# An adaLN transformer block: two-part fp32r stacks for half of the attention scores

**Profile.** One profiled execution on the slowest core, in us unless ns is written; L12 is line 12 of the kernel. 1 busy time (PEld: TensorE's weight loads), 2 busy tenths in 40 slices (PEclk: granted clock), 3 DMA queues, 4 the chain that ended last, 5 costly groups with the idle time before them and its releaser, 6 DMA issues.

```text
span 162.5 us, 4477 instructions
## 1 busy us (share of the span) xinstructions
PE 152.8 (94%) x1934; PEld 129.1 (79%) x1934; DVE 118.5 (73%) x222; ACT 92.9 (57%) x149; POOL 88.4 (54%) x94
## 2 busy tenths in 40 slices
PE   6889999999996999999999999989999999999991
PEld 2567675887784578798999899976778999999990
DVE  1459797999789998999961997736533585776744
ACT  3117999789212797524673415688871475855810
POOL 5234279309999757000999400498794304875551
PEclk9999996999999999999999999999999999999999
DMA  4999940250000000000000000000200001000101
GB/s 132 378 391 413 372 157 4 34 232 2 4 0 4 0 4 0 4 0 0 4 0 2 4 0 4 0 4 0 67 2 6 0 4 64 0 0 4 65 0 65
DMA packets 6091, 9.86 MB, mean 61 GB/s; under 512 B 820, under 2 KB 4788, under 8 KB 5688
## 3 DMA queue, kind: packets, MB, share of 16 engines
q1 hardware_dynamic: 5512, 9.50, 16.5%
q10 hardware_dynamic: 560, 0.07, 0.3%
HBM read 8.52 MB, written 1.06 MB: 59 GB/s over the span
## 4 chain that ended last, share of the span: by engine, by line
PE 83%; DVE 8%; ACT 3%; DMA 3%; issue 1%; SPq 0%; DVEq 0%
PE PS L1467 18%; PE PS L1366 9%; PE PS L1485 7%; DVE nparts L874 6%; PE PS L1437 6%; PE PS L1411 5%; PE PS L1384 5%; PE PS L1374 4%; PE PS L1457 3%; PE PS L1345 3%; DMA wmod_sb<-in_wmod 3%; PE PS L1322 2%; PE PS L1392 2%; PE PS L1495 2%; PE PS L1445 2%; ACT probs L517 2%
## 5 line engine op out<-in xcount | busy, mean ns | idle before, releaser
L874 DVE TENSOR_REDUCE nparts<-PS 128x6 f32<-128x768 f32 x32 | 29.0, 949 | 4.5 <-PE PS L1392 4.5
L1467 PE MATMUL PS<-h2p,wguT 128*128 128x256 f32 x240 | 31.0, 286 | 0.0
L1467 PEld LDWEIGHTS PS<-h2p,wguT 128*128 128x128 f32 x240 | 29.5, 191 | 0.3
L517 ACT ACTIVATE probs<-PS 128x768 f32<-128x768 f32 x32 | 24.0, 821 | 4.3 <-PE PS L1420 3.8
L296 POOL TENSOR_TENSOR wg<-wpr,gate 128x512 f32<-128x512 f32 x4 | 9.7, 2434 | 20.3 <-PE PS L1457 13.7
L291 POOL TENSOR_SCALAR_AFFINE_SELECT probs<-probs 128x1024 f32<-128x1024 f32 x12 | 15.1, 1270 | 3.7 <-ACT probs L517 3.7
L312 POOL TENSOR_TENSOR hsq<-hsq 128x512 f32<-128x512 f32 x11 | 15.0, 1366 | 2.7 <-ACT hsq L547 2.4
L533 ACT ACTIVATE sg<-PS 128x512 f32<-128x512 f32 x15 | 8.8, 590 | 13.0 <-PE PS L1467 13.0
L1366 PE MATMUL PS<-hT,wqk 128*128 128x256 f32 x64 | 15.2, 385 | 0.7 <-ACT hT L486 0.7
L242 POOL TENSOR_TENSOR hp<-hb,hp 128x512 fp32r<-128x512 f32 (+1 forms) x7 | 8.8, 1257 | 12.1 <-ACT hp L542 12.0
L921 DVE TENSOR_TENSOR hb<-sg,PS 128x512 f32<-128x512 f32 x15 | 10.2, 684 | 5.3 <-ACT sg L533 5.0
(11 more groups left out here) (132 smaller groups left out, 321.2 us busy)
## 6 DMA issues: line engine op xcount, KB each, us to landing
wraw<-in_w_gate_up SPq DMA_DIRECT2D x2, 1024.0 KB, 11.4
xs<-in_x SPq DMA_DIRECT2D x4, 256.0 KB, 6.3
wmod_sb<-in_wmod SPq DMA_DIRECT2D x1, 1024.0 KB, 10.6
wraw<-in_w_down SPq DMA_DIRECT2D x1, 1024.0 KB, 16.6
gate<-gates SPq DMA_DIRECT2D x1, 1024.0 KB, 5.1
out_x<-ob SPq DMA_DIRECT2D x8, 128.0 KB, 1.8
wmod_sb<-in_wmod SPq DMA_DIRECT2D x1, 512.0 KB, 4.3
wqk<-in_w_attn SPq DMA_DIRECT2D x1, 512.0 KB, 5.8
```

The lines of the kernel that those rows point to most:

```text
L517: return nc.scalar.activation(probs[:, u, 2 * h:2 * h + 2, :], two_banks(at)[:, :, 0:HW], ACT.Exp, scale=SCALE)
L874: return nc.vector.tensor_reduce(nparts[b % 2][:, u, 2 * h:2 * h + 2, 0:3], two_banks(at)[:, :, 0:HW].rearrange("p a (k n) -> p a k n", n= ...
L1467: last = mm(bank(at + g)[:, i * T:(i + 1) * T], wguT[:, n % CT, col:col + P], h2p[:, n // CT, n % CT, :], start=(n == 0), stop=(n == 2 * C ...
```

**Old kernel.**

| what | value |
|---|---|
| time, median of 2 runs | 165.38 us (164.42 to 166.34) |
| profiled execution: time, span | 164.26 us, 162.5 us |
| TensorE busy | 152.8 us (94%), 1934 matmuls |
| VectorE busy | 118.5 us (73%) |
| ScalarE busy | 92.9 us (57%) |
| GpSimd busy | 88.4 us (54%) |
| chain that ended last | TensorE 83%, VectorE 8%, ScalarE 3%, DMA 3% |
| mean granted TensorE clock | 0.989 |

**Task.**

```python
h = layernorm(x) * (1 + ca) + sa                 # sa, ca, ga, sb, cb, gb from silu(c) @ wmod
q, k, v = split(h @ w_attn + b_attn)             # 16 heads of 16 channels
att = softmax(where(causal, q @ k.T / 4, -inf))
x = x + ga * ((att @ v) @ w_proj + b_proj)
h = layernorm(x) * (1 + cb) + sb
g, u = split(h @ ternary(w_gate_up).T)           # groups of 64 share one scale
h = rms_norm(silu(g) * u)
x = x + gb * (h @ ternary(w_proj).T)
```

**Change tried.** Batches 0 and 1 keep their f32 scores. For batches 2 and 3, q and k are split into a high and a low fp32r part. The columns of q and k in `w_attn` are reordered, so that the two heads of a group of 32 rows alternate row by row. For each parity e the rows of head e hold the high part of q, and the other rows the low part, put there by a DMA between partitions; the same rows of k hold one part of k twice. Each f32 product becomes two fp32r products that add up in PSUM. `plus_weights` now writes bf16, and ScalarE widens the result to fp32r. The transfer for the first modulation is cut in two, and fillers (`keep_warm`, 512 columns of bf16) are put into the opening (between the groups of the modulation and behind the first `turn_x`) and, 3, 4 and 2 at a time, ahead of three calls of scores. The lists of calls of all engines are put in another order, with other PSUM banks and some calls on another engine.

```diff
+WHOLE = (0, 1)
+            q_stack.append(sb(f"q_stack{i}", [P, CT, 2, T], F32R))
+            k_stack.append(sb(f"k_stack{i}", [P, CT, 2, 2, T], F32R))
+        q_low = sb("q_low", [P, CT, T], F32R)
+        stacked = [[[sem(f"stacked{b}_{t}_{e}") for e in range(2)] for t in range(CT)] for b in range(B)]
...
             def load_wmod(i):
-                cols = slice(0, 2 * C) if i == 0 else slice(2 * C, 6 * C)
+                cols = (slice(0, C), slice(2 * C, 6 * C), slice(C, 2 * C))[i]
...
+            def stack_heads(b, t, e):
+                own, other = slice(e, P, 2), slice(1 - e, P, 2)
+                sp.dma_start(q_stack[b % 2][other, t, e, :].bitcast(F32), q_low[own, t, :].bitcast(F32)).then_inc(stacked[b][t][e], 16)
+                sp.dma_start(k_stack[b % 2][other, t, :, e, :].bitcast(F32),
+                             k_stack[b % 2][own, t, :, e, :].bitcast(F32)).then_inc(stacked[b][t][e], 16)
...
+            sp.wait_ge(heads_low_done, 1)
+            stack_heads(2, 0, 0)
+            stack_heads(2, 0, 1)
...
+            def heads_high(b, t, at):        # ScalarE; the last of the four calls on VectorE
+                src = bank(at)
+                nc.scalar.activation(q_stack[b % 2][:, t, :, :], twice(src[:, 0:T]), ACT.Identity, bias=q_bias(t))
+                return nc.scalar.activation(k_stack[b % 2][:, t, 0, :, :], twice(src[:, T:2 * T]), ACT.Identity, bias=k_bias(t))
+            def widened(i):                  # ScalarE
+                dst = wguT[:, i, :] if i < CT else wdnT[:, :, :].rearrange("p t n -> p (t n)")
+                return nc.scalar.activation(dst, wmag[:, chunk(i)], ACT.Copy)
...
+            def heads_low(b, t, at):         # VectorE
+                src = bank(at)
+                nc.vector.scalar_tensor_tensor(q_low[:, t, :], src[:, 0:T], q_bias(t), q_stack[b % 2][:, t, 0, :].bitcast(F32),
+                                               ALU.add, ALU.subtract)
+                return nc.vector.scalar_tensor_tensor(k_stack[b % 2][:, t, 1, :, :], twice(src[:, T:2 * T]), k_bias(t),
+                                                      k_stack[b % 2][:, t, 0, :, :].bitcast(F32), ALU.add, ALU.subtract)
...
             def plus_weights(i):
-                dst = wguT[:, i, :] if i < CT else wdnT[:, :, :].rearrange("p t n -> p (t n)")
-                return nc.vector.tensor_tensor(dst, wmag[:, chunk(i)], wb[:, chunk(i)], ALU.add)
+                return nc.vector.tensor_tensor(wmag[:, chunk(i)], wmag[:, chunk(i)], wb[:, chunk(i)], ALU.add)
...
             def scores_by_query(b, u, at, at2):
-                for g in range(4):
-                    rows = slice(ROWS * g, ROWS * (g + 1))
-                    mm(to[g][:, 0:T], q_sb[b % 2][rows, t, P:T], k_sb[b % 2][rows, t, e, :], start=True, stop=False)
+                for part in range(1 if b in WHOLE else 2):
+                    for g in range(4):
+                        rows = slice(ROWS * g, ROWS * (g + 1))
+                        mm(to[g][:, 0:T], q_heads(b, rows, t, e)[:, P:T], k_heads(b, rows, t, part, e), start=(part == 0), stop=False)
...
+            gate_up(0, 0, 4).then_inc(gate_up_done, 1)
+            pe.wait_ge(residual_done, 2)
+            pe.wait_ge(heads_low_done, 1)
+            gate_up(0, 1, 2).then_inc(gate_up_done, 1)
+            gate_up(0, 2, 6).then_inc(gate_up_done, 1)
+            pe.wait_ge(heads_low_done, 2)
+            gate_up(0, 3, 0).then_inc(gate_up_done, 1)
+            pe.wait_ge(stacked[2][0][0], 32)
+            pe.wait_ge(hidden_done, 3)
+            scores_by_query(2, 0, 2, 6).then_inc(scores_by_query_done, 1)
```

More of the change, by code:

```diff
@@ L104, in adaln_block @@
         h2 = sb("h2", [P, CT, T])
+        with ExitStack() as first:
+            grow_sign, grow_mag = (first.enter_context(nc.sbuf_tensor(n, [B, 2 * C], F32)) for n in ("grow_sign", "grow_mag"))
         sg = sb("sg", [P, 2, 2 * T])
@@ L132, in adaln_block @@
                              "gates_out", "gate_in", "out_sent"))
-        wmod_in = [sem(f"wmod_in{i}") for i in range(2)]
+        wmod_in = [sem(f"wmod_in{i}") for i in range(3)]
         wraw_in = [sem(f"wraw_in{i}") for i in range(QCH)]
@@ L223, in _ @@
             sp.dma_start(bpr[:, :], b_proj.unsqueeze(0).to_broadcast([P, C])).then_inc(bpr_in, 16)
[L224 to L230, removed]
+            send_gates()
+            spread_gates()
+            sp.wait_ge(heads_low_done, 1)
+            stack_heads(2, 0, 0)
+            stack_heads(2, 0, 1)
+            sp.wait_ge(heads_low_done, 2)
+            stack_heads(2, 1, 0)
+            stack_heads(2, 1, 1)
+            sp.wait_ge(heads_low_done, 3)
+            stack_heads(3, 0, 0)
+            stack_heads(3, 0, 1)
+            sp.wait_ge(heads_low_done, 4)
+            stack_heads(3, 1, 0)
+            stack_heads(3, 1, 1)
+            send_out(0)
+            send_out(1)
+            send_out(2)
+            send_out(3)
             sp.wait_ge(out_sent, 16 * QB * B)
@@ L246, in chunk, with twice, q_bias, k_bias @@
             return slice(i * QW, (i + 1) * QW)
+        def twice(a):
+            return a.unsqueeze(1).to_broadcast([P, 2, T])
+        def q_bias(t):
+            return bqk[:, t:t + 1]
+        def k_bias(t):
+            return bqk[:, 4 * CT + t:4 * CT + t + 1]
         def values_place(b, at):
@@ L1129, in _ @@
+            h2_low(0).then_inc(h2_low_done, 1)
             dve.wait_ge(ternary_done, 3)
             less_weights(2).then_inc(less_weights_done, 1)
-            maxima(2, 1, 1, 6).then_inc(maxima_done, 1)
+            dve.wait_ge(heads_high_act, 1)
+            heads_low(2, 0, 3).then_inc(heads_low_done, 1)
+            dve.wait_ge(project_out_done, 2)
+            dve.wait_ge(biased_x_done, 2)
+            residual(1, 2).then_inc(residual_done, 1)
             dve.wait_ge(less_weights_done, 3)
@@ L1144, in _ @@
+            heads_low(2, 1, 0).then_inc(heads_low_done, 1)
+            dve.wait_ge(silus_done, 1)
+            dve.wait_ge(widened_done, 3)
+            hidden(0, 0, 4).then_inc(hidden_done, 1)
+            dve.wait_ge(silus_done, 2)
+            hidden(0, 1, 2).then_inc(hidden_done, 1)
             dve.wait_ge(silus_done, 3)
             hidden(0, 2, 6).then_inc(hidden_done, 1)
-            dve.wait_ge(hidden_high_done, 2)
-            hidden_low(nc.vector, 0, 1).then_inc(hidden_low_dve, 1)
-            dve.wait_ge(silus_done, 4)
@@ L1168, in _ @@
+            dve.wait_ge(heads_high_dve, 1)
+            heads_low(3, 1, 4).then_inc(heads_low_done, 1)
+            dve.wait_ge(silus_done, 5)
+            hidden(1, 0, 0).then_inc(hidden_done, 1)
+            dve.wait_ge(maxima_done, 24)
             split_maxima(2).then_inc(split_maxima_done, 1)
-            dve.wait_ge(silus_done, 5)
-            hidden(1, 0, 6).then_inc(hidden_done, 1)
+            dve.wait_ge(silus_done, 6)
+            hidden(1, 1, 2).then_inc(hidden_done, 1)
             dve.wait_ge(hidden_high_done, 5)
@@ L1317, in modulation @@
                 for j in range(2):
+                    if n == 0 and j == 1:
+                        pe.wait_ge(wmod_in[2], 16)
                     for t in range(CT):
@@ L1324, in modulation @@
                                       start=(k == 0), stop=(k == CT - 1))
+                        if n == 0 and (j, t) != (1, CT - 1):
+                            keep_warm(1, NBANKS - 1)
                 return last
@@ L1376, in project_v, with q_heads, k_heads @@
                 return last
+            def q_heads(b, rows, t, e):
+                return q_sb[b][rows, t, :] if b in WHOLE else q_stack[b % 2][rows, t, e, :]
+            def k_heads(b, rows, t, part, e):
+                return k_sb[b][rows, t, e, :] if b in WHOLE else k_stack[b % 2][rows, t, part, e, :]
             def scores_by_query(b, u, at, at2):
@@ L1381, in scores_by_query @@
                 to = [bank(j) for j in (at, at + 1, at2, at2 + 1)]
-                for g in range(4):
-                    rows = slice(ROWS * g, ROWS * (g + 1))
-                    mm(to[g][:, 0:T], q_sb[b % 2][rows, t, P:T], k_sb[b % 2][rows, t, e, :], start=True, stop=False)
-                for g in range(4):
-                    rows = slice(ROWS * g, ROWS * (g + 1))
-                    mm(to[g][:, T:HW], q_sb[b % 2][rows, t, 0:P], k_sb[b % 2][rows, t, e, 0:P], start=False, stop=False)
+                for part in range(1 if b in WHOLE else 2):
+                    for g in range(4):
+                        rows = slice(ROWS * g, ROWS * (g + 1))
+                        mm(to[g][:, 0:T], q_heads(b, rows, t, e)[:, P:T], k_heads(b, rows, t, part, e), start=(part == 0), stop=False)
+                for part in range(1 if b in WHOLE else 2):
+                    for g in range(4):
+                        rows = slice(ROWS * g, ROWS * (g + 1))
+                        n = P
+                        mm(to[g][:, T:T + n], q_heads(b, rows, t, e)[:, 0:P], k_heads(b, rows, t, part, e)[:, 0:n], start=False, stop=False)
                 for i in range(4):
```

(204 more changed lines are left out.)

871 lines of the change are left out of this document (405 added, 466 removed).

**Outcome.** The kernel now needs 4.3% more time.

The changed kernel takes 170.72 us (median of 11 runs, 170.05 to 173.78) against 165.17 us (median of 10). The ratio is 1.0428, 95% interval 1.0389 to 1.0468: slower by 4.3%. Executions of one kernel scatter by some per cent (the kernel before took 163.1 to 169.4 us over all rounds), so ratios compare the fast executions of each kernel alone. The profiled execution took 170.25 us with a span of 168.5 us. Its mean granted clock was 0.973 (0.989 before). TensorE was busy for 153.0 us (152.8 before), so a longer span means that it stood idle longer: 168.5 - 153.0 = 15.5 us against 9.7. The chain of waits has TensorE at 69% and VectorE at 21%; before it was 83% and 8%.

A forecast was written before the change was run, and what follows sets the result against it. TensorE was taken to set the time where the change acts. 5.6 + 0.7 + 0.9 - 1.0 - 1.2 = 5.0 us off a time between 164.3 and 165.4 gave 159.8 us, range 154.5 to 165.5.

The forecast's parts named there:

- The step that failed: VectorE: VectorE in batches 2 and 3: three widenings lose 2.6 us, four `heads_low` add 6 us; charged 1.2 us.
- the stacks: Scores of batches 2 and 3: two fp32r parts take 0.36 instead of 0.86 us in 16 calls; 5.6 us gained.
- The clock: Granted clock of 0.91 from 20 to 40 us, worth up to 1.8 us; new order and fillers give back 0.9.
- The opening: First modulation starts half before its second weights arrive, and `turn_x` no longer waits for the columns; 0.7 us gained.
- The fillers: Nine fillers of 512 columns after the opening, at about 0.24 us each; charged 1.0 us.
- The other side: Batches 2 and 3: 128-column fp32r products no cheaper, TensorE waiting on high, low, DMA, scores; 169 us, slower chance 0.12.

**Why the prediction was wrong.**

The forecast was a gain of 5 us; the kernel lost 5.5.

**The main cause.** The time was lost in a stop of TensorE of 4.7 us, ahead of the scores of batch 1, and in the low clock behind it. In the changed kernel VectorE takes 15 us of ternary work, from 30.4 to 45.2 us, ahead of maxima whose scores are ready at 41.5 us. From 36.6 us on GpSimd multiplies the gates into the weights and adds the biases at the same time, and bf16 operations of VectorE on two SBUF tensors that take 1.22 us alone take up to 2.30 us. TensorE stands still until the first of these maxima is there, and its granted clock falls from 2.4 to 1.2 GHz and stays there until after 50 us, which costs about 2 us more: the calls behind the stop took 4.8 us, and 2.8 with GpSimd held back. With GpSimd's work alone held back until behind those maxima, the kernel took 164.3 us instead of 170.7; with the maxima moved ahead of the last two of these operations, and ScalarE's first widening behind its exponentials, 166.3 us. The Trainium skill has the clash as a rule ("SBUF — State Buffer", section "Who interferes with whom"): "A DVE instruction with two SBUF inputs contends with a GpSimd instruction that reads SBUF". The trace agrees, 1.22 against up to 2.30 us. Which engine pays is not the same each time: at 66 us of the changed kernel one such operation of VectorE kept its 1.22 us, and GpSimd's gating beside it took 2.26 us instead of 1.27. The maxima, which read PSUM, took 1.81 us for two beside GpSimd's work, no more than elsewhere (0.95 us in the mean for one).

**The step that failed: VectorE.** The prediction charged 1.2 us for VectorE, as a difference of loads: 2.6 us less for the widening, 6 us more for the low parts. Both loads were about right (3 x (2.28 - 1.39) = 2.7 us less; the low parts took 3.0 + 1.9 = 4.9 us). What it left out is the order, and the stretch in which the order mattered. It looked at VectorE from 60 to 80 us, and from 63 us on took TensorE to set the time; the loss arose between 41 and 51 us, for which it charged nothing. A new order of calls decides which operation stands ahead of which maxima, and what GpSimd does beside it: in the kernel before VectorE was ready first and waited 1.1 us for the scores of batch 1, in the changed kernel the scores waited for VectorE. Three groups of ternary operations got slower by 3 x (0.72 + 0.49 + 0.36) = 4.7 us, more than the widening saved. The trace of before had a sign of the clash: there one gating of GpSimd's took 5.90 us where the others took about 1.3 us, beside VectorE's ternary operations. That VectorE would pay the next time it did not show as plainly (one of its operations took 1.76 us instead of 1.21). But the diff had the order of GpSimd's and VectorE's lists, and the prediction did not lay them side by side.

**Without the stop** the forecast gain of 5 us would still not have come. With GpSimd held back the kernel took 164.3 us, level with the kernel before: the stacks gave 2.8 us where 5.6 were forecast, and the rest of the change cost about as much (167.1 us with the stacks undone as well).

**The scores.** The prediction took 5.6 us for the stacks, from 0.12 us for an fp32r product at the pace of `gate_up`. The products of two parts took 0.44 us for 256 columns and 0.17 us for 128, where 0.24 and 0.12 were assumed: 0.25 us saved in each of 16 calls, about 4.0 us on the chain. In the time the stacks were worth 2.7 us (173.5 us without them) and 2.8 us with the stop mended (167.1 against 164.3). Right in direction, half in size. The sum set a measured f32 call against a new one at the pace of a long series. The f32 call itself lay above such a pace: eight f32 products of 256 columns in the projection of batch 0 took 3.69 us, so by an estimate from that the call would take 0.46 + 0.23 = 0.69 us, and it took 0.86. The new call, at 0.61 for 0.36, kept that surplus and added a little. Why it stays, and where the rest of the 4.0 us went, no run shows.

**The clock.** The prediction expected 0.9 us back. The dip of 20 to 40 us (a mean clock of 0.91 there) did go, but the stop made a deeper one, 0.83 from 40 to 60 us, and the mean clock of the whole execution fell from 0.989 to 0.973.

**The opening** was given 0.7 us. The first projection of batch 0 started at 9.33 us instead of 9.52: 0.2 us.

**The fillers** ahead of the calls of scores were charged 1.0 us; on the chain they take 1.46 + 1.02 + 0.59 = 3.1 us, the first of these at 1.2 GHz. Without them the median did not fall clearly, so their net price stays open.

**The other side** that was named, narrow products no cheaper than f32 ones and scores late through the low parts and transfers, was not what happened: the 128-column products fell from 0.22 to 0.17 us, and the kernel is slower without the stacks. That its 169 us lies near the measured 170.7 is chance; the stop came in batch 1, which has no stacks.

**What stays open.** With the stop mended and the stacks undone the kernel took 167.1 us, 2% above the kernel before. Its TensorE waits three times for about 1 us for maxima ahead of calls of scores, where the longest such wait of the kernel before is 0.3 us; no run tested that. What the maxima's place alone is worth, with ScalarE's order kept, was not run either.

**What to carry to other kernels.**

When a diff reorders the lists of several engines, do not add up loads: lay the lists side by side, find the small operation that the critical engine needs next (here 0.95 us of maxima), and count what stands ahead of it on its engine. Count that queue with what runs beside it: operations on two SBUF tensors on VectorE took up to nearly twice as long here while GpSimd worked, and one wait that held GpSimd back was worth more (6.4 us) than the faster products (2.8 us). A stop of several us on TensorE can cost more than its length: here the clock fell in the stop of 4.7 us, and the work behind it took 4.8 us for 2.8.

**What the runs showed of the hardware.**

- Beside GpSimd's elementwise work, bf16 operations of 128x2048 with two SBUF inputs on VectorE took 1.74 to 2.30 us instead of 1.22, and GpSimd's bias operations 1.70 and 2.12 us where they took 0.72 and 1.26 us otherwise. Not always did both pay: at 66 us VectorE's operation kept 1.22 us and GpSimd's gating took 2.26 us instead of 1.27.
- In the kernel before one gating of GpSimd's lasted 5.90 us instead of about 1.3, through several operations of VectorE that followed each other without a gap, and ended 1.1 us after the last of them.
- The sum of `plus_weights` took 2.28 us with an fp32r output (kernel before), and 1.21 to 1.22 us with a bf16 one where GpSimd did not slow it.
- Two fp32r parts of a 32-row product with 256 columns, four groups side by side, took 0.44 us on the chain against 0.64 us for f32; with 128 columns 0.17 against 0.22 us. That is 0.25 us saved per call, half of what the pace of `gate_up`'s full-height products had promised.
- In the stop of 4.7 us the granted clock fell to 1.2 GHz, and it was still there from 46.3 to 50 us, with TensorE at work again: the first q-k products took 1.17 us for 0.64.
